# A four-layer graph network on one core: dense layers and batch norms with features on the partitions, node queries stored by group, weights and clears issued beside other work

## The chip, the core and the metric

The program runs on one NeuronCore of a Trainium2 chip. A core has TensorE (PE; the profile shows its weight loads apart, as PEld), VectorE (DVE), ScalarE (ACT), GpSimd (POOL) and SyncE (SP), each with a queue of its own, 16 DMA engines, and two on-chip memories: SBUF and PSUM, both with 128 partitions. PSUM is used here as eight banks of 512 f32 columns. The metric is the device time of one launch in microseconds; lower is better.

## What is computed

There are N = 6250 nodes with D = 64 features and E = 200000 edges, sorted by destination (in `src`, `dst`). Four message-passing networks run one after the other, each on a layer norm of the running sum x. The change touches the dense ends of the second and third:

```python
h = jnp.maximum(_layernorm(x, axis=-1), 0.0)      # second: weighted sum
agg = jax.ops.segment_sum(h[src] * edge_weight[:, None], dst, num_segments=n)
y = agg + h
y = relu(bn(y @ W1 + b1, gamma1, beta1))          # bn: mean and variance over all nodes
y = relu(bn(y @ W2 + b2, gamma2, beta2))
x = x + y

h = jnp.maximum(_layernorm(x, axis=-1), 0.0)      # third: attention, 8 heads of 16
q = h @ Wq
...                                               # logits q.k, softmax over each node's edges, sum of v: upd [N, 128]
out = h @ W_self + upd @ W_out
x = x + bn(out, gamma, beta)
```

The first network is three layers of log-sum-exp aggregation, the fourth three layers of graph attention. Everything is f32.

## The kernel before

Nodes are held in 49 tiles (`NT`) of 128, node on the partition: `x_sb` is `[128, 49, 64]`. Edges are held in 128 chunks, one to a partition, and walked column by column.
Each network has an **edge loop**. POOL issues one indirect DMA per column of 128 edges (line 685), PE or DVE work on the rows that arrive, DVE runs the segment scans, and SP stores the records. After the loop comes `collect` (from line 454): POOL gathers each node's last record, 49 indirect DMAs in seven groups (`SEVENTHS`); SP loads the 3.2 MB matrix `selection` into `select` (line 476) and then whatever is listed in `beside` (line 478); PE multiplies 49 times by `select` (line 507), **after waiting for `select` and for all of `beside`**, since both count on one semaphore, `loaded`; ACT copies 49 results (line 545) and only then does its part of the join; DVE joins each seventh (lines 1198 to 1200 in the weighted sum, 1479 to 1501 in the attention).

Then comes the **dense end**. `linear` takes four node tiles at a time (`GROUPS`): PE transposes them (line 416), ACT copies them out (line 435), PE multiplies (line 425), DVE adds the bias or copies (lines 443 to 447). `batch_norm` has PE multiply all 49 tiles by a matrix of ones twice, to get the sums over the nodes (line 1032: once of the values, once of the squares), with DVE passes over all 3136 columns before, between and after (lines 1040, 1041, 1047, 1048, 1050). The weighted sum runs `linear` and `batch_norm` twice and adds to `x_sb` (line 1213); the attention runs `linear` twice, `batch_norm` once, and adds (line 1561).

Round these stand: `load_weights` blocks (line 349), each waited for to the end; the block that stores `table` and `table_q` (line 363) between the query layer and the attention's edge loop; the load of `c_w` at the head of `edges_attention`; a clear of the record buffer `rec[1]` by DVE (line 1372), which stands ahead of the semaphore counts (line 1378) for which POOL's first gather waits; and `clear_by_first` (lines 332 and 337), which clears a DRAM table for the fourth network.

## Time and profile before

| what | us |
|---|---|
| three runs of the kernel | 18815.26, 18822.29, 18823.14 |
| median | 18822.29 |
| the profiled execution, its own time | 18814.93 |
| its span in the trace | 18813.2 |

The profiled execution is 7.4 us under the median. Busy shares of the span are PE 71%, POOL 70%, DVE 66%, ACT 12%. The page's slices show the stages one after the other: log-sum-exp to about 6730, the weighted sum to 8744, the attention to 13060, and three graph-attention layers to the end. The shares mix stages with different limits, so the views below are of stretches of the trace: busy time by stage, groups of instructions by line, and the timeline. All times in them are us from the span's start.

### The profile page before, as it was taken

The numbers are of one execution on the slowest core, as the hardware profiler recorded it, in microseconds if no ns is written. First come the engines' busy times: TensorE is split into PE (matmuls) and PEld (weight loads), VectorE is DVE, ScalarE is ACT, GpSimd is POOL, SyncE is SP. The second block draws the span as 40 slices with busy tenths as digits, with TensorE's granted clock in tenths as the row PEclk, the third lists the DMA queues.
The fourth block names the chain that finished last, engine by engine and source line by source line (L and its number), as shares of the span: only waits on it lengthen the run. The fifth ranks groups of instructions, "written<-read, shape, count | busy, mean of one in ns | idle before, by whom it ended". The sixth has DMA issues, their size and how long they took to land. (4 is left out here: it accounts for less than half of the span.)

```text
span 18813.2 us, 221894 instructions
## 1 busy us (share of the span) xinstructions
PE 13439.9 (71%) x68945; PEld 8580.3 (46%) x68945; DVE 12474.5 (66%) x36096; ACT 2220.2 (12%) x3853; POOL 13088.0 (70%) x13910
## 2 busy tenths in 40 slices
PE   4555435443555559996888988895799769986997
PEld 2223312222222235555777777774455535553554
DVE  5777656665666656663878888885566656665666
ACT  2222222222322310000000000000000000000000
POOL 5777577775777657772777777772777577757776
PEclk6555555555555578885999999996788778877887
DMA  2333233332333322222999999993222222222222
GB/s 83 125 112 125 96 104 119 120 126 83 120 124 128 114 72 67 68 68 68 235 246 236 241 242 237 244 241 79 61 69 69 60 62 70 69 61 58 69 72 67
DMA packets 780106, 2214.52 MB, mean 118 GB/s; under 512 B 328266, under 2 KB 341228, under 8 KB 727324
## 3 DMA queue, kind: packets, MB, share of 16 engines
q1 hardware_dynamic: 201964, 1030.36, 16.4%
q0 software_dynamic: 437184, 506.22, 13.6%
q10 hardware_dynamic: 140336, 670.41, 13.3%
q8 instruction: 297, 4.87, 0.1%
q14 instruction: 325, 2.66, 0.1%
HBM read 1338.30 MB, written 867.64 MB: 117 GB/s over the span
## 5 line engine op out<-in xcount | busy, mean ns | idle before, releaser
L685 POOL DMA_INDIRECT got<-table,index x6024 | 5759.5, 956 | 1816.6 <-issue 1816.1
L645 PE MATMUL banks<-hot,parts 128*128 128x512 bf16 x19200 | 4502.8, 399 | 507.0 <-DVE kept_half L672 507.0
L685 POOL DMA_INDIRECT got<-table_a,index x3960 | 3746.7, 946 | 1192.1 <-issue 1191.3
L1333 PE MATMUL banks<-c_w,zt 64*128 64x256 f32 x28224 | 3350.0, 390 | 90.2 <-DVE logit L1391 47.0
L645 PEld LDWEIGHTS banks<-hot,parts 128*128 128x128 bf16 x19200 | 1970.2, 103 | 3002.4 <-DVE kept_half L672 569.9
L758 PE MATMUL banks<-ea,w 64*128 64x256 f32 (+1 forms) x1600 | 945.6, 692 | 2896.0 <-ACT hid L874 2844.1
L1333 PEld LDWEIGHTS banks<-c_w,zt 64*128 64x128 f32 x28224 | 2734.1, 192 | 511.2 <-DVE logit L1391 88.8
L571 DVE COPY index<-src_i 128x49 int32 x224 | 49.0, 219 | 3179.7 <-DMA got<-table,index 2229.2
L685 POOL DMA_INDIRECT xg<-table,index x1568 | 1483.5, 946 | 782.0 <-issue 477.6
L758 PEld LDWEIGHTS banks<-ea,w 64*128 64x128 f32 x1600 | 393.3, 305 | 3404.2 <-ACT hid L874 2972.2
L685 POOL DMA_INDIRECT qg<-table_q,index x1568 | 1486.9, 948 | 477.9 <-issue 471.1
L779 PE MATMUL banks<-w,hid 128*128 128x256 f32 x3136 | 1632.3, 675 | 0.0
L658 PE MATMUL banks<-fold,kept_half 128*128 128x64 f32 x8192 | 1429.1, 356 | 70.7 <-ACT got L680 70.7
L658 PEld LDWEIGHTS banks<-fold,kept_half 128*128 128x128 f32 x8192 | 1384.0, 267 | 107.7 <-ACT got L680 92.2
L813 DVE TENSOR_TENSOR_SCAN rec<-banks,rec,got 128x49 f32<-128x49 f32 x5664 | 1204.2, 313 | 186.3 <-ACT got L895 186.3
L1678 DVE TENSOR_TENSOR_SCAN rec<-banks,rec,got 128x49 f32<-128x49 f32 x6144 | 1317.6, 298 | 3.4
L801 DVE TENSOR_TENSOR_SCAN rec<-banks,rec,got 128x49 f32<-128x49 f32 x6144 | 1305.3, 317 | 0.0
L672 DVE SCALAR_TENSOR_TENSOR kept_half<-half,halves,banks 128x512 f32<-128x512 f32 x1024 | 696.0, 743 | 900.6 <-PE banks L645 881.8
L1385 DVE TENSOR_TENSOR zt<-hc,banks 128x1152 f32<-128x1152 f32 x784 | 1065.4, 1359 | 308.9 <-PE banks L1321 185.3
L665 DVE TENSOR_SCALAR hot<-banks,lanes 128x512 bf16<-128x512 f32 x1792 | 1191.0, 744 | 17.2 <-PE banks L621 17.2
L779 PEld LDWEIGHTS banks<-w,hid 128*128 128x128 f32 x3136 | 918.1, 324 | 479.5 <-issue 341.4
L1426 DVE TENSOR_TENSOR_SCAN rec<-banks,rec 128x56 f32<-128x56 f32 x3712 | 884.1, 335 | 0.0
(351 smaller groups left out, 11542.3 us busy)
## 6 DMA issues: line engine op xcount, KB each, us to landing
hc<-in_edge ACTq DMA_DIRECT2D x1576, 288.0 KB
record<-rec SPq DMA_DIRECT2D x96, 3136.0 KB, 14.4
wg<-edge_net SPq DMA_DIRECT2D x392, 512.0 KB
record<-rec SPq DMA_DIRECT2D x96, 1617.0 KB, 5.8
edge_net<-net_out ACTq DMA_DIRECT2D x64, 2048.0 KB
record<-rec SPq DMA_DIRECT2D x29, 4032.0 KB, 18.9
got<-table,index POOLq DMA_INDIRECT x6024
edge_net<-net_out ACTq DMA_DIRECT2D x32, 2176.0 KB
```

The costliest lines, as they stand in the source:

```text
L645: last = nc.tensor.matmul(bank[w][:, :], self.parts[:, k, j:j + 2, :].rearrange("p j f -> p (j f)"), self.hot[g][:, u, :], start=u == 0 an ...
L658: last = nc.tensor.matmul(self.rows[:, t * D:(t + 1) * D], self.kept_half[g][:, w, t * P:(t + 1) * P], fold[:, :], start=w == 0, stop=w == ...
L665: v.tensor_scalar(self.hot[g][:, u, :], self.code[g], lanes[:, u:u + 1], None, ALU.is_equal).then_inc(self.hot_ready.sem, 1)
L685: nc.gpsimd.indirect_dma_start(where[:, t, :], None, source, bass.IndirectOffsetOnAxis(ap=index[:, t:t + 1], axis=0)).then_inc(filled, 16)
L758: nc.tensor.matmul(hid_bank[:, 0:w * P], w1[:, :], ea[:, c:c + w, :].rearrange("k c e -> k (c e)"), start=True, stop=True).then_inc(net_hi ...
L779: last = nc.tensor.matmul(out_bank[:, k * 2 * O:(k + 1) * 2 * O], hid[g % 2][:, k * P:(k + 1) * P], w2[:, :], start=False, stop=k == w - 1)
L801: last = v.tensor_tensor_scan(now[:, :, f], flags, got[b][:, :, f], past[:, T - 1, f:f + 1], ALU.add, ALU.max)
L813: last = v.tensor_tensor_scan(now[:, :, D + f], fall[:, :, k], got[b][:, :, f], past[:, T - 1, D + f:D + f + 1], ALU.mult, ALU.add)
L1333: last = nc.tensor.matmul(product[p % 2][:, c, :], zt[p % 2][c * D:(c + 1) * D, k, :], c_w[c * D:(c + 1) * D, k, :], start=k == 0, stop=k ...
L1385: v.tensor_tensor(zt[p % 2][:, :, :], sh[p % AHEAD], along(xt[p % 2], S), ALU.mult).then_inc(z_ready.sem, 1)
L1426: last = v.tensor_tensor_scan(now[:, :, o], fall[:, :, o // DH], now[:, :, o], past[:, T2 - 1, o:o + 1], ALU.mult, ALU.add)
L1678: last = v.tensor_tensor_scan(now[:, :, f], fall[:, :], got[b][:, :, f], past[:, T - 1, f:f + 1], ALU.mult, ALU.add)
```

## The change

`linear` and `batch_norm` of the two dense ends are replaced by two functions, `weighted_network` and `attention_network`, one block each. A pair of node tiles (128 nodes, 2 x 64 features) is transposed at once into `[128, 128]`: the 64 features of both tiles on the partitions, nodes on the columns. 25 pairs make 3200 columns (`WIDE`), worked in six chunks of 512 and one of 128 (`CHUNKS`). The weight matrix stands twice on the diagonal of a 128 x 128 stationary matrix and the nodes stream past. Biases, gamma and beta become one number per partition. The sums over the nodes become DVE reductions along the columns; `fold`, now twice 64 wide, adds the two halves by a matmul of one column. Squares and the normalising pass are ACT activations with a bias and a scale per partition. The second dense layer works on the first's output as it stands; at the end the columns are transposed back and added to `x_sb`.

```diff
+WIDE = P * (NT + 1) // 2
+CHUNKS = [(c, min(512, WIDE - c)) for c in range(0, WIDE, 512)]
...
+            def statistics(self, v, n, gamma, beta):
...
+                for k, (c, w) in enumerate(CHUNKS):
+                    rows, valid = (slice(0, P), w) if k + 1 < len(CHUNKS) else (slice(0, D), TAIL)
+                    v.wait_ge(self.moved.sem, n * len(CHUNKS) + k + 1)
+                    last = v.tensor_reduce(self.sums[rows, 0, k:k + 1], self.y[rows, c:c + valid], X, ALU.add)
+                self.link(v, last)
+                v.tensor_reduce(self.total[:, 0:1], self.sums[:, 0, :], X, ALU.add).then_inc(self.summed.sem, 1)
+                v.wait_ge(self.folded.sem, 2 * n + 1)
+                v.tensor_scalar(self.col[:, 0:1], bank[7][:, 0:1], -1.0 / N, None, ALU.mult).then_inc(self.centred.sem, 1)
+                for k, (rows, cols) in enumerate(self.pieces):
+                    v.wait_ge(self.squared.sem, n * len(self.pieces) + k + 1)
+                    last = v.tensor_reduce(self.sums[rows, 1, k:k + 1], self.squares[rows, cols], X, ALU.add)
...
+            def normalise(self, s, n, out, func):
+                s.wait_ge(self.centred.sem, n + 1)
+                for rows, cols in self.pieces:
+                    s.activation(self.squares[rows, cols], self.y[rows, cols], ACT.Square, bias=self.col[rows, 0:1]).then_inc(self.squared.sem, 1)
+                s.wait_ge(self.varied.sem, n + 1)
+                s.activation(self.col[:, 2:3], self.col[:, 1:2], ACT.Sqrt).then_inc(self.rooted.sem, 1)
+                s.wait_ge(self.scaled.sem, n + 1)
+                for c, w in CHUNKS:
+                    s.activation(out[:, c:c + w], self.y[:, c:c + w], func, bias=self.col[:, 5:6], scale=self.col[:, 4:5]).then_inc(self.normed.sem, 1)
...
-                        pe.wait_ge(loaded.sem, loaded.base + 16 * (1 + len(beside)))
+                        pe.wait_ge(loaded.sem, loaded.base + 16)
...
+                        if by_group is not None:
+                            for n, (g0, m) in enumerate(GROUPS):
+                                sp.wait_ge(vec.sem, vec.base + n + 1)
+                                sp.dma_start(nodes(by_group)[:, g0:g0 + m, :], dst[:, g0:g0 + m, :]).then_inc(stored.sem, 16)
...
-                        v.memset(rec[1][:, :, :], 0.0).then_inc(tails[1].sem, 1)
+                        v.memset(rec[1][:, T2 - 1, :], 0.0).then_inc(tails[1].sem, 1)
...
+                        with nc.Block() as block:
+                            @block.sync
+                            def _(sp):
+                                sp.dma_start(wq[:, :], a["L2_gnn_Wq"]).then_inc(loaded.sem, 16)
+                                for c in range(2):
+                                    for m, name in enumerate(("Cqk", "Cv")):
+                                        sp.dma_start(c_w[c * D:(c + 1) * D, :, m * O:(m + 1) * O],
+                                                     a[f"L2_gnn_{name}_s"].rearrange("(s d) o -> d s o", d=D)).then_inc(c_w_here.sem, 16)
+                                sp.wait_ge(loaded.sem, loaded.base + 16)
+                            @block.gpsimd
+                            def _(g):
+                                g.memset(rec[1][:, :, :], 0.0)
...
+                        linear(q[:, :, :], h_sb, wq[:, :], D, O, whole=(table, h_sb), by_group=table_q)
...
-        clear_by_first()
-        graph_attention_layers()
```

What `beside` held is now waited for by SP alone, at the block's end. The weighted sum's matrices and columns move from `load_weights` into its `collect`; only the edge weights stay in the load ahead. The attention's `collect` takes, beside the table and its own weights, the clear of `by_first` and the twelve loads of the fourth network; three memsets for it (128, 256 and 1617 columns) stand ahead of it on DVE. `c_w` is loaded in the block that loads `wq`, and PE waits for it ahead of the edge loop. The helper for the one-hot columns keeps one set of semaphores for its four uses, with a base added to each wait.

PE in the weighted sum's dense end, before: the head of the first `linear` and the first `batch_norm` (`turned` is the transposed group, `mid` its product; `linear` goes on in this manner for 13 groups):

```order
L416 MATMUL banks<-ident,hc 64x128 x8
L425 MATMUL banks<-w,turned 128x64 x4
L416 MATMUL banks<-ident,hc 64x128 x4
...
L425 MATMUL banks<-w,turned 128x64 x5
L407 UNCONDITIONAL_BRANCH
L1025 UNCONDITIONAL_BRANCH
L1032 MATMUL banks<-mid,ones 128x64 x48
L1032 MATMUL banks<-mid,ones_last 128x64
L1032 MATMUL banks<-hc,ones 128x64 x48
L1032 MATMUL banks<-hc,ones_last 128x64
```

and now the whole of that dense end from its last two chunks on (`rows_wide` holds the transposed pairs, `diagonal` the weights, L1053 is `fold`):

```order
L1134 MATMUL banks<-ident,collected 128x128
L1139 MATMUL banks<-rows_wide,diagonal 128x512
L1139 MATMUL banks<-rows_wide,diagonal 128x128
L1053 MATMUL banks<-total_col,fold 128x1 x2
L1143 MATMUL banks<-rows_wide,diagonal 128x512 x6
L1143 MATMUL banks<-rows_wide,diagonal 128x128
L1053 MATMUL banks<-total_col,fold 128x1 x2
L1110 MATMUL banks<-ident,rows_wide 128x128 x25
L1125 UNCONDITIONAL_BRANCH
```

The two passes by `ones` are gone, and the second layer has no transposes of its own.

SP between the weighted sum's `collect` and the attention's edge loop, before:

```order
L349 DMA wq<-in_L_gnn_Wq 64x128
L345 UNCONDITIONAL_BRANCH
L360 UNCONDITIONAL_BRANCH
L363 DMA table<-hc 128x49x64
L363 DMA table_q<-q_nodes 128x49x128
L359 UNCONDITIONAL_BRANCH
L346 UNCONDITIONAL_BRANCH
L349 DMA c_w<-in_L_gnn_Cqk_s 64x9x128
```

and now:

```order
L1682 DMA wq<-in_L_gnn_Wq 64x128
L1685 DMA c_w<-in_L_gnn_Cqk_s 64x9x128
L1685 DMA c_w<-in_L_gnn_Cv_s 64x9x128
L1685 DMA c_w<-in_L_gnn_Cqk_s 64x9x128
L1685 DMA c_w<-in_L_gnn_Cv_s 64x9x128
L1679 UNCONDITIONAL_BRANCH
L396 UNCONDITIONAL_BRANCH
L399 DMA table<-hc 128x49x64
L403 DMA table_q<-q_nodes 128x4x128 x12
L403 DMA table_q<-q_nodes 128x128
```

The loads of `c_w` went ahead of the query layer, and the one store of `table_q` became thirteen inside it.

## Rows read from the trace of the kernel before

**Rows 1.** Busy time by stretch; the first line names the columns.

```profile
core 0: us, PE busy (x) PEld busy (x) DVE busy (x) ACT busy (x) POOL busy (x), PEclk, DMA share, GB/s
...
8548.00:8645.00 97.00, 78.35 (x347) 71.08 (x348) 22.07 (x22) 7.62 (x14) 0.00 (x0) 0.50 0.00 1
...
9800.00:12800.00 3000.00, 2692.60 (x22161) 2171.57 (x22161) 2479.66 (x6360) 43.79 (x73) 2248.79 (x2375) 0.96 0.97 240
...
12956.00:12966.00 10.00, 9.31 (x86) 8.99 (x85) 3.11 (x8) 4.14 (x8) 0.00 (x0) 1.00 0.00 0
...
8584.00:8605.00 21.00, 20.73 (x98) 20.77 (x98) 0.00 (x0) 0.00 (x0) 0.00 (x0) 0.50 0.00 1
```

**Rows 2.** Groups by line on POOL: busy us, mean ns, idle before, releaser.

```profile
L685 POOL DMA_INDIRECT qg<-table_q,index x1568 | 1486.9, 948 | 477.9 <-issue 471.1 <-DVE logit L1391 6.7
L685 POOL DMA_INDIRECT xg<-table,index x1568 | 1483.5, 946 | 782.0 <-issue 477.6 <-DVE primed L1378 304.4
...
L192 POOL MEMSET ident<- 128x128 f32 x1 | 0.2, 205 | 0.0
```

**Rows 3.** Timeline of the weighted sum's dense end: start, length, instruction, idle before.

```profile
8545.09 0.62 DVE L1200 TENSOR_TENSOR hc<-collected,hc 128x448 f32<-128x448 f32 x1
8548.36 1.89 PE L416 MATMUL banks<-ident,hc 128*64 128x128 f32 x8 [36.77 <-PEq L473]
...
8560.73 1.06 PE L416 MATMUL banks<-ident,hc 128*64 128x128 f32 x4
...
8740.21 3.43 DVE L1213 TENSOR_TENSOR x_sb<-x_sb,hc 128x3136 f32<-128x3136 f32 x1 [0.30 <-PEq L1024]
```

**Rows 4.** Groups by line and shape on ACT and DVE: what sizes cost there.

```profile
L887 ACT ACTIVATE banks<-rec 128x1470 f32<-128x1470 f32 x160 | 227.3, 1421 | 1756.9 <-DVE rec L801 1756.9
L435 ACT ACTIVATE turned<-banks 64x512 f32<-64x512 f32 x96 | 56.6, 591 | 284.8 <-PE banks L416 284.8
...
L1662 DVE TENSOR_REDUCE got<-scored 128x8 f32<-128x512 f32 x96 | 66.0, 688 | 3.3
L1668 DVE TENSOR_TENSOR banks<-rec 128x1 f32<-128x1 f32 x96 | 16.2, 168 | 3.3
```

**Rows 5.** Timeline of PE: a 256-column product, and the attention's first `linear`.

```profile
4000.27 2.08 PE L779 MATMUL banks<-w,hid 128*128 128x256 f32 x4
...
12951.83 1.06 PE L425 MATMUL banks<-w_out,turned 128*128 128x64 f32 x8
```

**Rows 6.** Timeline of DVE at the load of the weighted sum's weights.

```profile
6741.77 3.42 DVE L374 TENSOR_REDUCE stat<-x_sb 128x49 f32<-128x3136 f32 x1 [11.37 <-PEq L345]
```

**Rows 7.** Timeline of DVE from the weighted sum's end to the attention's edge loop.

```profile
8746.44 3.42 DVE L374 TENSOR_REDUCE stat<-x_sb 128x49 f32<-128x3136 f32 x1 [2.80 <-PEq L345]
...
8804.88 0.89 DVE L447 COPY q_nodes<-banks 128x512 f32<-128x512 f32 x2 [1.66 <-PE banks L425]
...
8835.50 0.43 DVE L1368 MEMSET logit<- 128x448 f32 x1 [29.73 <-PEq L345]
...
8838.86 6.78 DVE L1372 MEMSET rec<- 128x8064 f32 x1 [1.63 <-issue]
```

**Rows 8.** Timeline of both `collect` stages: weighted sum, then attention.

```profile
8479.87 0.33 SPq L476 DMA_DIRECT2D select<-selection  x1
...
8490.45 21.14 PE L507 MATMUL banks<-chain,select 128*128 128x64 f32 x98 [8.96 <-DMA select<-selection]
...
12856.72 0.33 SPq L476 DMA_DIRECT2D select<-selection  x1
...
12878.70 14.69 PE L507 MATMUL banks<-chain,select 128*128 128x144 f32 x98 [16.99 <-DMA vecs<-in_L_gnn_beta]
...
12944.99 1.94 PE L416 MATMUL banks<-ident,collected 128*128 128x128 f32 x8 [51.60 <-PEq L473]
```

**Rows 9.** Timeline of DVE from the attention's end to the fourth network.

```profile
13056.59 3.43 DVE L1561 TENSOR_TENSOR x_sb<-x_sb,hc 128x3136 f32<-128x3136 f32 x1 [0.55 <-PEq L1024]
...
13075.74 3.42 DVE L374 TENSOR_REDUCE stat<-x_sb 128x49 f32<-128x3136 f32 x1 [13.64 <-PEq L345]
```

More of the change, by code:

```diff
@@ new lines, in pair_tiles, with turn_bank, tiles_back @@
+        def pair_tiles(k):
+            c, w = CHUNKS[k]
+            return range(2 * c // P, 2 * (c + w) // P, 2)
+        def turn_bank(n):
+            return bank[7 - n % 2]
+        def tiles_back(pe, norm, wide_rows, n, back):
+            for k, (c, w) in enumerate(CHUNKS):
+                pe.wait_ge(norm.normed.sem, n * len(CHUNKS) + k + 1)
+                for at in range(0, w, P):
+                    last = nc.tensor.transpose(bank[k][:, at:at + P], wide_rows[:, c + at:c + at + P], ident[:, :])
+                last.then_inc(back.sem, 1)
@@ L1026, in _ @@
                     def _(pe):
-                        for k, what in enumerate((src, dst)):
-                            if k == 1:
-                                pe.wait_ge(vec.sem, vec.base + 3)
-                            for j in range(NT):
-                                last = nc.tensor.matmul(bank[k][:, 0:D], (ones_last if j == NT - 1 else ones)[:, :], what[:, j, :],
-                                                        start=j == 0, stop=j == NT - 1)
-                            last.then_inc(mm.sem, 1)
+                        pe.wait_ge(cleared.sem, 1)
@@ new lines, in _ @@
+                        norm.fold(pe, 0)
+                        for k, (c, w) in enumerate(CHUNKS):
+                            pe.wait_ge(norm.normed.sem, k + 1)
+                            nc.tensor.matmul(bank[k][:, 0:w], diagonal[:, 1, :], rows_wide[:, c:c + w], start=True, stop=True).then_inc(norm.made.sem, 1)
+                        norm.fold(pe, 1)
+                        tiles_back(pe, norm, rows_wide, 1, back)
+                    @block.scalar
+                    def _(s):
+                        for n in range(len(CHUNKS) + 1):
+                            if n < len(CHUNKS):
+                                c, w = CHUNKS[n]
+                                s.wait_ge(turned.sem, n + 1)
+                                s.activation(rows_wide[:, c:c + w], turn_bank(n)[:, 0:w], ACT.Copy).then_inc(copied_rows.sem, 1)
+                            if n >= 1:
+                                norm.move(s, 0, n - 1, cols[:, 0:1])
+                        norm.normalise(s, 0, rows_wide, ACT.Relu)
+                        for k in range(len(CHUNKS)):
+                            norm.move(s, 1, k, cols[:, 3:4])
+                        norm.normalise(s, 1, rows_wide, ACT.Relu)
@@ new lines, in _, with edges_weighted_sum @@
+                        for k in range(len(CHUNKS) - 2, len(CHUNKS)):
+                            norm.move(s, 0, k, None)
+                        norm.normalise(s, 0, final, ACT.Identity)
+                    @block.vector
+                    def _(v):
+                        v.memset(h_rows[:, NT, :], 0.0).then_inc(cleared.sem, 1)
+                        norm.statistics(v, 0, cols[:, 0:1], cols[:, 1:2])
+                        add_tiles(v, back)
+        def edges_weighted_sum(rec, weight, diagonal):
@@ L1266, in pairs_joined @@
                     return i * CP + (p + 1 + PRIMED)
-                load_weights([(c_w[c * D:(c + 1) * D, :, m * O:(m + 1) * O], a[f"L2_gnn_{name}_s"].rearrange("(s d) o -> d s o", d=D))
-                              for c in range(2) for m, name in enumerate(("Cqk", "Cv"))])
                 with nc.Block() as block:
```

329 lines of the change are left out of this document (206 added, 123 removed).

## The prediction

> **What bounds the kernel now.** I read the busy time by stretch first. The edge loops fill nearly all of the 18813 us and have POOL at 75% or more; in the attention's loop the 3136 gathers stand back to back, with only 0.3 us of issue between them (477.6 + 471.1 us over 3136) and 6.7 us of waiting for DVE [rows 1, 2]. So that loop lasts as long as POOL issues, and whatever lets POOL's first gather start earlier shortens the kernel in full. The loops themselves are not touched: same instructions on every engine, only semaphore numbers differ. What the change touches are the stretches between them, where one engine works at a time. There nothing is hidden: in the stretch 8548 to 8645 PE is busy 78 of 97 us at clock 0.50 (1.2 GHz) and DVE 22 us, one after the other [rows 1]. So I cost those stretches as chains, against the profiled execution (18814.9 us, 7.4 under the median), and shift the result by 7.4.
>
> **Weighted sum, dense end.** Now: from PE's first transpose at 8548.36 to the end of the add to x_sb at 8743.64, 195.3 us [rows 3]. The wait of 2.7 us ahead of it (8545.71 to 8548.36) stays. The new chain, step by step:
> - Prices. A transpose: four take 1.06 us of which the last shows its own 0.42, so 0.21 each at the low clock [rows 3]. A product with 512 moving columns: four instructions of 256 columns (two products, since an f32 product is two instructions) take 2.08 us, about 0.48 each; doubling the columns gives 0.95, so 1.9 us a product [rows 5]. ACT: 0.59 us for 512 columns and 1.42 for 1470, so about 1.0 for 1024. DVE: 0.69 for a reduction of 512, so about 1.2 for 1024, and 0.17 for one column [rows 4].
> - Layer 1: 25 transposes (5.3 us), six products and a short one (11.9), 1.0 for the first copy: 18.2 us with the clock low throughout. ACT's two passes a chunk (1.2 us) and DVE's 0.7 lie beside.
> - Mean: last move 0.3, reductions 0.4, the one-column matmul with its hop 0.5, scaling 0.2: 1.4 us.
> - Variance: three squares of 1.0 us on ACT with DVE's three reductions of 1.2 behind them (4.7), the short piece and the total 0.4, matmul 0.45, root 0.3, five one-column steps on DVE 1.15: 7.0 us.
> - Layer 2: first normalised chunk 0.65, then products alone, 11.9: 12.5 us with the clock low. Mean and variance again 8.4. Then transposes back behind ACT's normalising, 5.3 + 0.65 + last hops and add 0.95: 6.9.
>
> With the clock low throughout this is 18.2 + 8.4 + 12.5 + 8.4 + 6.9 = 54.4 us. **Which clock?** The attention's first linear, with transposes and products that use all 128 rows, was granted the full clock some 6 to 7 us after PE started: eight products took 1.06 us at 12951.83, and the stretch 12956 to 12966 shows 1.00 (2.4 GHz) [rows 1, 5]. Against it stands the pass by `ones`: 98 products, also with 128 rows, PE busy 20.7 of 21 us, granted 0.50 all through [rows 1]; those move 64 columns a load. The new products move 512 columns and so are more like the attention's loop, which holds 0.96 [rows 1]. I take the high clock after 6 us in each layer: layer 1 then is 1 + 6 + 11.2/2 = 12.6, layer 2 0.65 + 6 + 5.9/2 = 9.6, and the transposes back stay low. Sum 45.9 us, a gain of 149.4; with the low clock it is 140.9.
>
> The Trainium skill says in "TensorE: Matmul & The Clock Gate", Part 1, "What's actually happening", that the throttled clock is the default and that sustained PE activity releases it. Taken so plainly, PE at 99% busy in the pass by ones would have been released, and the trace shows that it was not; by the rule the new layers are released surely, by that row they may not be. That is the second rival below.
>
> **Attention, dense end.** Now 12944.99 to 13060.02, 115.0 us [rows 8, 9]. New: 74 transposes (15.7 us), 18 wide products (34.2) and two short ones (1.0), 1.0 for the first copy: 52 us low. With the high clock after 6 us: 1 + 6 + 45/2 = 29.5, and 2.4 more for places where PE waits for ACT's copy of the third transposed tile (0.4 a chunk): 31.9. Mean and variance 8.4; the table load ahead of the root (1.3) lies beside DVE's reductions. Back 6.9. Sum 47.2, a gain of 67.8; with the low clock 67.3, a gain of 47.7.
>
> **Weights of the weighted sum.** DVE waited 11.4 us for nine loads [rows 6]. The edge weights alone remain. Bounds: the load of one small matrix holds DVE 2.8 us [rows 7]; nothing saved is 11.4. The 0.8 MB at 240 GB/s, which the attention's loop moves [rows 1], adds 3.3 to 2.8: 6.1, a gain of 5.3. The sixteen small loads now stand behind `select` in `collect`, under 60 us of gathers, and cost nothing.
>
> **Query layer and start of the attention's loop.** From DVE's last copy (8805.77) to the next block's first memset (8835.50) the stores and the c_w load took 29.7 us [rows 7]. Now only the last small store remains, priced like the small load: 2.8 and 0.4 for the block's end, a gain of 26.5. The clear of `rec[1]`, 6.8 us ahead of POOL's first gather [rows 2, 7], leaves DVE and goes to POOL, into the block that waits for wq. It isn't hidden there. The bounds for 8064 columns on POOL are DVE's 6.8 us [rows 7] and 63 times POOL's 0.205 for 128 columns, 12.9 [rows 2]; I take 6.8, since so short an instruction is mostly fixed cost. With 0.6 for the block's ends that is 7.4 against 2.8 of the load: +4.6 there, -6.7 here, a gain of 2.1; at the upper bound it is a loss of 4.0.
>
> **The attention's `collect`.** PE's 49 products waited 17.0 us for the last of `beside` and started 22.0 us after `select` was issued; in the weighted sum, with nothing beside, 10.6 us after [rows 8]. All loads are in one queue, so `select` comes first: 11.4 us earlier. ACT must finish all 49 copies before its part of the join, and DVE's seven joins follow back to back to 12944.68, so DVE's end moves with ACT; the gathers would be bound only 3 to 4 us later. The three new memsets (2001 columns, at DVE's 6.78 us for 8064) cost 1.7: a gain of 9.7.
>
> **Clear and loads of the fourth network.** From the add's end (13060.02) to DVE's next reduction (13075.74) 15.7 us [rows 9]; 0.5 remains. Gain 15.2. The loads lie under the join; if that cover were gone they would cost about this again.
>
> **Sum.** 149.4 + 67.8 + 5.3 + 26.5 + 2.1 + 9.7 + 15.2 = 276.0 us. 18814.9 - 276.0 = 18538.9, and with 7.4 to the median **18546 us**.
>
> **The rivals.**
> 1. The forecast, 18530 to 18565. For it: every term replaces a chain measured here by a shorter one of the same engines.
> 2. The clock stays at 1.2 GHz in the new layers. It costs 8.5 + 20.1 us: 18575. For it the pass by ones, against it the first linear of the attention.
> 3. The loads don't hide: `select` shares its queue's bandwidth with the table, the clear and the twelve loads behind it (-9.7 of the gain), POOL's memset is at its upper bound (+6.1), thirteen stores end later than the linear by 10 us. Together 26: 18572. Against it: `select` moves before the rest was issued [rows 8].
> 4. The hops are cheaper than I have them, and the high clock comes at once in all three layers: about 15 to 25 less, 18525.
> 5. **Slower than before.** The attention's loop runs at a DMA share of 0.97 while POOL issues back to back [rows 1, 2]. If the transfers became the bound there, its 3136 gathers would have to go from 1.25 to over 1.34 us each (276 / 3136 = 0.09) before the gain is gone; at 1.40 the kernel is near 19010. Nothing that the loop moves is changed, so this needs an effect of where tensors now lie in memory. PE waits for gathered rows now and then already, which is all that speaks for it.
> 6. The change doesn't do what it says: a shared semaphore keeps one of the old waits. Each is a term of the sum above, 10 to 26 us: 18556 to 18572, inside the range.
>
> **How the numbers follow.** Forecast 0.64, clock low 0.15, loads not hidden (with case 6) 0.11, cheaper hops 0.07, slower 0.02, no change 0.01. The likeliest case gives 18546. For 8 in 10 the range takes in the forecast, the low clock and the unhidden loads singly, and both together (18546 + 28.6 + 26 = 18601) at its upper end; at the lower end case 4 and a little more: 18518 to 18600. A measurement of this kernel can tell 0.2% (38 us) from no change; all cases but the last two are beyond it. Faster 0.97, same 0.01, slower 0.02.
>
> **What would show it.** In the profile after: the weighted sum's dense end about 46 us long and the attention's 47, the products of 512 columns at about 0.95 us an instruction at first and half of that after some 6 us; the memset on POOL about 6.7 us with DVE idle beside it; the multiplication by `select` 10 to 11 us after its issue in both collects; DVE going on at once after the last add; the attention's edge loop as long as before (about 3950 us from first to last gather). It is wrong if an edge loop's length changes by more than 5 us, if the squares or the normalising pass on ACT take much over 1 ns a column, or if PE stays at 0.50 through the wide products.

## The result, and the profile after

| kernel, first job | median of its runs | profiled execution | its span |
|---|---|---|---|
| before | 18820.94 us (18815.26 to 18823.14) | 18814.93 | 18813.2 |
| changed | 18542.04 us (18535.56 to 18543.07) | 18535.56 | 18533.8 |

The ratio is 0.9852, with a 95% interval of 0.9834 to 0.9869. The forecast was 18546, its range 18518 to 18600. The two profiled executions differ by 279.4 us, and the forecast's sum was 276.0. Cut at the same events, the two traces add up as follows (differences of start times in the two timelines):

| stretch | before | changed | difference |
|---|---|---|---|
| start to the add that ends the log-sum-exp layers | 6730.40 | 6723.13 | -7.3 |
| load of the weighted sum's weights | 11.37 | 4.85 | -6.5 |
| its edge loop, to `collect`'s first gather | 1738.76 | 1736.53 | -2.2 |
| its `collect`, to PE's first transpose | 67.83 | 69.20 | +1.4 |
| its dense end | 195.28 | 44.07 | -151.2 |
| add to the layer norm (block of wq, clear on POOL) | 2.80 | 7.43 | +4.6 |
| layer norm and query layer | 59.33 | 59.33 | 0 |
| DVE's last copy to POOL's first gather | 40.86 | 5.62 | -35.2 |
| 3136 gathers | 3925.79 | 3931.06 | +5.3 |
| last gather to the copy of `last_rec` | 83.14 | 85.38 | +2.2 |
| that copy to PE's first transpose of the dense end | 89.43 | 81.30 | -8.1 |
| attention's dense end | 115.03 | 45.11 | -69.9 |
| add to the fourth network's layer norm | 15.72 | 0.31 | -15.4 |
| the fourth network | 5737.5 | 5740.5 | +3.0 |

The touched stretches (the ones of the prediction's terms) give -281.7 us and the rest +2.4, with single ones up to 7.3 either way. What makes most of those is a finding of its own, below. One of the rest isn't quite untouched: the weighted sum's `collect` has sixteen loads more in it. It was 67.8 us in the one profile of the kernel before and 68.1 to 70.0 in the thirteen profiles with the loads. No run takes them out again, so whether this 1 us or so is theirs stays open.

**The dense ends.** The weighted sum's in the timeline of the changed kernel (start, length, instruction, idle before), against [rows 3]:

```profile
8533.71 1.97 PE L1134 MATMUL banks<-ident,collected 128*128 128x128 f32 x8 [37.94 <-DVE collected L1163]
8535.51 2.07 PE L1139 MATMUL banks<-rows_wide,diagonal 128*128 128x512 f32 x2
...
8538.15 1.02 PE L1139 MATMUL banks<-rows_wide,diagonal 128*128 128x512 f32 x2
...
8539.21 0.69 ACT L1062 ACTIVATE y_wide<-banks,cols 128x512 f32<-128x512 f32 x1 [0.27 <-PE banks L1139]
...
8546.62 3.50 ACT L1091 ACTIVATE squares<-y_wide,norm_col 128x1024 f32<-128x1024 f32 x4 [1.49 <-DVE norm_col L1074]
8547.80 3.64 DVE L1077 TENSOR_REDUCE sums<-squares 128x1 f32<-128x1024 f32 x4 [1.22 <-ACT squares L1091]
...
8554.38 7.68 PE L1143 MATMUL banks<-rows_wide,diagonal 128*128 128x512 f32 x14 [2.11 <-ACT rows_wide L1096]
...
8572.06 4.65 PE L1110 MATMUL banks<-ident,rows_wide 128*128 128x128 f32 x25 [2.11 <-ACT rows_wide L1096]
...
8575.76 2.01 DVE L1118 TENSOR_TENSOR x_sb<-x_sb,banks 128x512 f32<-128x512 f32 x4 [0.16 <-PE banks L1110]
```

The same two instructions of 512 columns last 2.07 us at first and 1.02 from the second chunk on: the clock rose 4.3 us after PE's start. After that ACT's two passes a chunk (0.60 + 0.69) set the pace. The windows view shows the clock coming and going with each layer (columns as in [rows 1]; PE's granted clock is the third number from the right):

```profile
8533.00:8546.00 13.00, 10.78 (x39) 6.30 (x39) 4.57 (x10) 7.81 (x14) 0.00 (x0) 0.81 0.00 1
8546.00:8554.00 8.00, 0.97 (x4) 0.80 (x4) 4.75 (x11) 4.19 (x6) 0.00 (x0) 0.64 0.00 0
8554.00:8564.00 10.00, 7.99 (x16) 3.67 (x16) 4.25 (x8) 8.31 (x14) 0.00 (x0) 0.77 0.00 0
...
12760.00:12777.00 17.00, 15.67 (x68) 8.83 (x67) 2.74 (x4) 8.05 (x16) 0.00 (x0) 1.00 0.00 0
```

The last line is the attention's dense end, where PE is the bound: busy 15.67 of 17 us at the full clock. First PE's multiplication by `select` in the attention's `collect`, then the last seventh of the join, the start and the end of the dense end and what comes next, against [rows 8, 9]:

```profile
12680.73 14.45 PE L509 MATMUL banks<-chain,select 128*128 128x144 f32 x98 [5.89 <-DMA select<-selection]
```

```profile
12739.78 0.22 DVE L1634 TENSOR_TENSOR carried<-carried,nocarry 128x56 f32<-128x56 f32 x1 [0.84 <-DMA collected<-record,last_i]
...
12747.90 1.11 PE L1197 MATMUL banks<-ident,h_rows 128*128 128x128 f32 x4 [52.72 <-DVE h_rows L1221]
...
12783.05 1.28 ACT L1093 ACT_TABLE_LOAD   x1
...
12791.00 2.01 DVE L1118 TENSOR_TENSOR x_sb<-x_sb,banks 128x512 f32<-128x512 f32 x4 [0.17 <-PE banks L1110]
12793.32 3.42 DVE L361 TENSOR_REDUCE stat<-x_sb 128x49 f32<-128x3136 f32 x1 [0.30 <-PEq L1176]
```

PE's products now wait for `select` alone; the last seventh of the join (first row of the second fence) waits for its gathers, by 0.84 us; the table load lies under DVE's reductions; DVE goes on 0.3 us after the add.

**From the weighted sum to the attention's loop**, against [rows 7], first the block of wq, then the start of the loop:

```profile
8578.02 0.47 SPq L1682 DMA_DIRECT2D wq<-in_L_gnn_Wq  x1
8578.04 6.82 POOL L1691 MEMSET rec<- 128x8064 f32 x1 [50.69 <-POOLq L1125]
...
8585.20 3.42 DVE L361 TENSOR_REDUCE stat<-x_sb 128x49 f32<-128x3136 f32 x1 [7.43 <-PEq L1679]
```

```profile
8647.28 0.43 DVE L1523 MEMSET logit<- 128x448 f32 x1 [2.75 <-PEq L395]
...
8650.16 0.95 POOL L692 DMA_INDIRECT xg<-table,index  x1 [65.30 <-DVE primed L1533]
...
8675.14 0.68 PE L1475 MATMUL banks<-ident,xg 128*128 128x128 f32 x2 [25.94 <-DMA qg<-table_q,index]
```

POOL's memset lasts as long as DVE's did (6.82 against 6.78 us) and POOL's first gather comes 8.2 us earlier after the block's first memset (2.9 against 11.1). One row raised a doubt: PE's first turn comes 27.9 us after that memset, and 27.6 before, so the first consumer did not start earlier, and the 3136 gathers took 5.3 us longer than before. Was the head start paid back inside the loop?

### The profile page after: what moved, and what is told of

It reads as the page before. It is cut to its first block and busy times, and to the rows that moved or that the text cites. A ratio compares the mean times of both kernels' runs of the same rounds, so it can differ in the third digit from the quotient of the medians.

```text
span 18533.8 us, 219518 instructions
## 1 busy us (share of the span) xinstructions
PE 13216.7 (71%) x67614; PEld 8389.1 (45%) x67998; DVE 12423.4 (67%) x36095; ACT 2239.6 (12%) x3882; POOL 13108.6 (71%) x13911
## 3 DMA queue, kind: packets, MB, share of 16 engines
q8 instruction: 289, 4.73, 0.1%
## 5 line engine op out<-in xcount | busy, mean ns | idle before, releaser
L652 PE MATMUL banks<-hot,parts 128*128 128x512 bf16 x18816 | 4447.1, 398 | 537.9 <-DVE kept_half L679 497.2
```

The lines of the kernel that those rows point to most:

```text
L652: last = nc.tensor.matmul(bank[w][:, :], self.parts[:, k, j:j + 2, :].rearrange("p j f -> p (j f)"), self.hot[g][:, u, :], start=u == 0 an ...
```

## The experiments

The experiments ran in three jobs, each on a chip of its own (1 to 4, 5 to 8, 9 to 12). In the first job and these three the kernel before had medians of 18820.9, 18838.3, 18799.0 and 18808.4 us. So whole kernels are compared within a job, and stretches between traces. Three terms were not undone one by one, and rest on the two timelines alone: the weighted sum's dense end, the load of its weights, and the clear and loads of the fourth network.

**1. The clear back on DVE.** Tests that doubt.

```diff
-                            @block.gpsimd
-                            def _(g):
-                                g.memset(rec[1][:, :, :], 0.0)
...
-                        v.memset(rec[1][:, T2 - 1, :], 0.0).then_inc(tails[1].sem, 1)
+                        v.memset(rec[1][:, :, :], 0.0).then_inc(tails[1].sem, 1)
```

> Undoes one part: the clear of the whole of rec[1] (8064 columns) goes back from POOL in the block that loads wq to DVE at the start of the attention's loop. Theory A, the loop lasts as long as POOL issues: the block of wq loses 4.6 us (7.4 to 2.8) and POOL's first gather comes 8.2 us later (2.9 to 11.1 us after the block's first memset), so the kernel is 3.6 us slower than the changed kernel, about 18546, and the 3136 gathers take 3931 us as they do there. Theory B, the head start is paid back inside the loop (the changed kernel's gathers took 3931.1 us from first to last against 3925.8 before): the gathers take 3926 again, the kernel is 1 to 5 us faster than the changed one, 18537 to 18541. Theory C, those 5.3 us are chance of the run: then the 3136 gathers differ by some us between kernels in no order, and A holds.

Measured: 18560.71 us (18543.45 to 18566.32), 277.6 under before. Timeline of DVE:

```profile
8598.52 3.42 DVE L361 TENSOR_REDUCE stat<-x_sb 128x49 f32<-128x3136 f32 x1 [4.16 <-PEq L1679]
...
8660.60 0.43 DVE L1523 MEMSET logit<- 128x448 f32 x1 [2.74 <-PEq L395]
...
8663.96 6.78 DVE L1527 MEMSET rec<- 128x8064 f32 x1 [1.63 <-issue]
```

The block of wq is 3.27 us shorter (7.43 to 4.16, not 2.8: c_w's four loads are issued there too), POOL's first gather 8.25 us later. The gathers took 3932.1 us, as in the changed kernel. The changed kernel itself, run again in experiment 5, took 3927.0 us with the head start. So the head start is kept, the clear's place is worth 5.0 us by these stretches, and theory B falls. The whole times are too coarse for it: 277.6 us under before here, 278.9 for the changed kernel in the first job. What differed was the mean length of a gather, which changes from execution to execution: 946.5 to 949.2 ns in fourteen profiles, in no order of the kernels. Two groups of the by-line view, of the changed kernel and of experiment 2 (busy, mean ns, idle before, as in [rows 2]):

```profile
L692 POOL DMA_INDIRECT qg<-table_q,index x1568 | 1489.5, 950 | 477.9 <-issue 466.6 <-DVE logit L1546 11.3
L692 POOL DMA_INDIRECT xg<-table,index x1568 | 1486.0, 948 | 542.9 <-issue 477.6 <-DVE primed L1533 65.3
```

```profile
L697 POOL DMA_INDIRECT qg<-table_q,index x1568 | 1488.0, 949 | 477.9 <-issue 467.2 <-DVE logit L1551 10.7
L697 POOL DMA_INDIRECT xg<-table,index x1568 | 1482.0, 945 | 513.5 <-issue 477.6 <-DVE primed L1538 36.0
```

PE's first turn comes 27.9 us after the loop's first memset whether POOL starts 2.9 or 11.1 us after it: the trace names the gathered rows (`qg`) as what it waits for, so it is late because its rows are, not because POOL is. In a loop that lasts as long as POOL issues that costs nothing.

**2. The clear under the linear.** Same block as above removed, and in the query layer's `linear`:

```diff
+                    @block.gpsimd
+                    def _(g):
+                        if clear is not None:
+                            g.memset(clear, 0.0)
```

> The clear of rec[1] stays on POOL, but is issued in the block of the query layer's linear (35 us, POOL idle) and not in the block that waits for wq. Both theories: the block of wq lasts 2.8 us in place of 7.4, POOL's first gather still comes 2.9 us after the loop's first memset; 4.6 us faster than the changed kernel, about 18537. A rival: the memset slows DVE's copies out of PSUM beside it, up to 7 us longer linear, then no gain. It should be visible in the linear's length (34.8 us from first to last product).

Measured: 18547.22 us (18523.06 to 18550.77), 291.0 under before. The block of wq takes 4.16 us, the linear 34.8 as before, the first gather comes 2.9 us after the loop's first memset as in the changed kernel: 3.27 us gained by stretches, not 4.6, since the load is 4.16 us with c_w's issues behind it. Against experiment 1 the stretches give 11.5 us less (8.25 and 3.27), the medians 13.5; the rest is within the spread of the runs.

**3. One wait for all loads again.**

```diff
                         pe.wait_ge(loaded.sem, loaded.base + 16)
+                        if beside:
+                            pe.wait_ge(beside_here.sem, beside_here.base + 16 * len(beside))
```

> Undoes one part: in collect PE waits again for every load that stands beside select, in the weighted sum (17 loads) and in the attention (21). My step: ACT's copies are what the join waits for, so both move. The attention's products then start when the last of the 20 other loads has landed; issue alone of them takes SP 28 us after select (12670.4 to 12698.7), so about 32 us after select instead of 10.9: 21 us later, and the join's end moves with it by 20 (its last seventh waits for its gathers by 0.8 us now, so nothing is caught back): 18562 with the attention alone. In the weighted sum the join waits for the gathers, which end 62 us after they start; there the wait costs 0 to 5 us. Sum 18560 to 18567. Rival, that gathers are the bound and ACT's copies have slack of over 10 us: 18550 or less.

Measured: 18574.29 us (18560.03 to 18583.02), 264.0 under before. PE in the attention's `collect`:

```profile
12709.81 10.45 PE L511 MATMUL banks<-chain,select 128*128 128x144 f32 x60 [28.25 <-DMA vecs<-in_L_gnn_b]
```

PE's products came 33.2 us after `select`, in place of 10.9, and the stretch from the first gather to the join's end was 99.2 us against 77.1: 22.1 us, all of it passed on. (There are 22 loads beside `select`; I had counted 20.) In the weighted sum it stayed at 69.1 us against 68.9: nothing, as the gathers are the bound. In the kernel before, from the first gather to PE's first transpose were 87.6 us, 10.2 more than in the changed one (77.4): that is what the wait had cost; with the new loads beside it, it would cost 22. Separating it is what lets those loads hide.

**4. Stores after the linear.**

```diff
-                        linear(q[:, :, :], h_sb, wq[:, :], D, O, whole=(table, h_sb), by_group=table_q)
+                        linear(q[:, :, :], h_sb, wq[:, :], D, O)
+                        store_nodes([(table, h_sb), (table_q, q[:, :, :])])
```

> Undoes one part: the table of h_sb and the queries are stored by one block after the linear, as before, and not group by group inside it; c_w still loads early. Theory A (the stores in the linear are hidden but for the last small one): the block of stores took 17.5 to 20 us before of the 29.7 between DVE's last copy and the loop, now 2.75 stand there; with the block about 19 to 21 us: the kernel is 17 us slower, 18559. Rival: the thirteen stores inside the linear slow it, or the transfers left over delay the first gathered rows (PE's first turn came 27.9 us after the loop's first memset in the changed kernel and 27.6 before, though POOL began 8.2 us earlier); then undoing costs less than 14 us and the first turn comes 20 us after the first memset.

Measured: 18567.59 us (18562.52 to 18570.13), 270.7 under before. DVE idles 18.97 us in place of 2.75 ahead of the loop:

```profile
8677.19 0.43 DVE L1523 MEMSET logit<- 128x448 f32 x1 [18.97 <-PEq L346]
```

That is 16.2 us, theory A. The linear is 34.8 us long with and without the thirteen stores in it. In the whole times, experiment 2 of the same job is 20.4 us faster, and the stretches give 19.5 (16.2 and 3.27). PE's first turn came 26.4 us after the first memset and not 20, so the stores inside the linear are not what delays it.

**5. The changed kernel again**, beside the next three.

> The changed kernel once more, as the base for the three beside it, and as a test of what varies by itself. Expected: the stretches that the change does not touch differ from the first profile by chance (the products of the three log-sum-exp layers took 17.5 to 24.5 us each in six profiles, the mean gather of the attention 947 to 949 ns); the touched ones agree with it: weighted sum's dense end 43 to 45.5 us, attention's 44 to 45.5, 2.5 us from DVE's last copy to the loop's first memset and 3.1 on to the first gather, 7.4 us from the add to the layer norm.

Measured: 18518.90 us (18516.12 to 18524.55), 280.1 under before. Touched stretches: weighted dense end 44.5, attention's 45.1, 2.7 + 2.9 us from DVE's last copy to the loop's first memset and on to the first gather, and 7.4 us, as expected.

**6. Products of 128 columns.** In the weighted sum (the attention alike, with the pieces as the outer loop):

```diff
-                                nc.tensor.matmul(bank[n - 1][:, 0:w], diagonal[:, 0, :], rows_wide[:, c:c + w], start=True, stop=True).then_inc(norm.made.sem, 1)
+                                for at in range(0, w, P):
+                                    last = nc.tensor.matmul(bank[n - 1][:, at:at + P], diagonal[:, 0, :], rows_wide[:, c + at:c + at + P], start=True, stop=True)
+                                last.then_inc(norm.made.sem, 1)
```

> Changes one size: each product with 512 moving columns in both dense ends becomes four with 128 (the attention's in an order that ends one group before it starts the next, so its weights are loaded again for each). Theory A, it is the transposes and products with all 128 rows that get the high clock, whatever their width: PE's granted clock rises 3 to 7 us after its start as in the changed kernel; a transpose of 128 columns shows a pitch of 0.11 us at the high clock, so a product about 0.25 and four about 1.0 against 0.87: weighted 44 to 46 us (ACT's 1.30 us a chunk still hides them), attention 45.1 + 7 x 3 x 0.15 = 48 us. Theory B, my prediction's second rival, short products keep it at 0.50 as in the pass by ones: weighted 53 us, attention 67 us.

Measured: 18514.06 us (18507.04 to 18524.86), against 18518.90 for the changed kernel: no difference. Dense ends 43.3 and 45.3 us. The clock rose 3.3 and 5.4 us after PE's start. Theory A; even the 3 us more that I expected in the attention are not there.

**7. Idle products that keep PE busy.**

```diff
+                    for _ in range((5, 2)[k]):
+                        nc.tensor.matmul(bank[6][:, 0:512], ident[:, :], busy, start=True, stop=True)
...
+                            pe.wait_ge(vec.sem, vec.base + (6 if online else 3) + 6 * vec_steps)
+                            for _ in range(4 if online else 1):
+                                nc.tensor.matmul(bank[0][:, 0:512], ident[:, :], select[:, 0:512], start=True, stop=True)
```

> Adds work that nothing needs: products of ident and 512 columns of x_sb into a free bank while PE would wait: one (weighted sum) or four (attention) beside the last seventh of the join, and five and two behind the two folds of each batch norm. Theory: PE's low clock at the start of each layer is what is left to gain: layer 2 of the weighted sum took PE 7.7 us where ACT's moves alone need 4.8, the transposes back 4.65, the attention's first chunks at the low clock cost 3 us. Gain 2.5 + 0.5 in the weighted sum (41 us) and 3 + 0.5 in the attention (41.5): 6 us in all, 18536 on the scale of the first job. Rival: the clock is not granted for them, then each filler lasts 1.9 us, five of them 9.5 where 5 are free: 3 to 8 us slower in each statistics stage, 20 us in all.

Measured: 18507.01 us (18501.34 to 18527.83), 11.9 under the changed kernel, with runs that overlap its own (18516.12 to 18524.55). PE in the weighted sum's layer 2 and ahead of the attention's dense end:

```profile
8539.18 4.54 PE L1060 MATMUL banks<-x_sb,ident 128*128 128x512 f32 x10
...
8547.10 5.64 PE L1150 MATMUL banks<-rows_wide,diagonal 128*128 128x512 f32 x14 [0.29 <-ACT rows_wide L1102]
```

```profile
12717.03 6.18 PE L514 MATMUL banks<-select,ident 128*128 128x512 f32 x8 [42.69 <-DVE collected L1661]
```

Layer 2's fourteen instructions took 5.64 us in place of 7.68, and the weighted dense end 41.8 us, 2.8 less. The attention's was 44.1, 1.0 less: the four products ended 3.7 us before it began and the clock had fallen again. A part of the expected 6 us: 3.8 by the stretches.

**8. The attention's dense end as before**: `linear` twice, batch norm by `ones`, add.

```diff
-                attention_network(h_rows, upd, own_diagonal, out_halves, cols)
+                linear(tmp[:, :, :], upd[:, :, 0:O], w_out[:, :], O, D)
+                linear(total[:, :, :], h_sb, w_self[:, :], D, D, add_to=tmp[:, :, :])
+                batch_norm(agg, total[:, :, :], tmp[:, :, :], vecs[:, 0, :], vecs[:, 1, :], False)
```

> Undoes one part: the attention's dense end is the old one (two linears by row groups, batch norm by ones, add), all else stays, its loads beside the join too. It should be as long as before, 115 us from PE's first transpose to the add's end, against 45.1: 70 us slower than the changed kernel; with the two memsets that it does not need 0.4 less, so 69.5. If it comes out at less than 60, something else than the dense end itself brought part of the attention's gain.

Measured: 18579.97 us (18568.80 to 18597.88), 61.1 slower than the changed kernel in the same job. The old dense end took 104.0 us here (12734.91 to 12838.93), not 115.0. The missing 11 us are clock, and the windows view shows where (here, then in the profile of before):

```profile
12760.00:12777.00 17.00, 16.52 (x121) 13.76 (x120) 4.89 (x12) 5.59 (x10) 0.00 (x0) 0.95 0.00 1
12777.00:12800.00 23.00, 21.14 (x98) 20.98 (x98) 1.68 (x2) 1.28 (x1) 0.00 (x0) 0.50 0.00 0
```

```profile
12966.00:12990.00 24.00, 23.76 (x109) 18.97 (x108) 3.82 (x9) 5.46 (x10) 0.00 (x0) 0.56 0.00 1
```

The same second linear ran at 0.95 here and at 0.56 there. In both the pass by `ones` ran at 0.50. Here the clock had been high until 1.9 us before that pass began, and fell during the last products of the second linear.

**9. The changed kernel once more**, beside the last three.

> The changed kernel as the base for the three beside it: 279 to 281 us under the kernel before in this job too (280.1 in the last one, 278.9 in the first).

Measured: 18520.94 us (18502.86 to 18522.51), 287.5 under before, outside the 279 to 281 expected. Its dense ends took 44.3 and 44.7 us, as in the other profiles. So even the difference of two kernels in one job moves by some 9 us from job to job (278.9, 280.1, 287.5).

**10. Products of 64 columns**: `P` becomes `D` in the pieces of experiment 6.

> One size again: the products of both dense ends in pieces of 64 moving columns, as the pass by ones has them. With 128 the granted clock rose as with 512. Prices: eight instructions of such products (four products) last 1.00 us at the high clock in a log-sum-exp linear and 1.81 at the low one, so a product of 512 columns now is about 2.0 or 3.6 us. Theory A, the width has no part in it: high clock from about 4 to 7 us on; weighted 50 to 58 us, attention 65 to 75 us; together 35 us slower than the changed kernel. Theory B, with 64 columns the clock stays low through the products: weighted about 73 us, attention 95 to 105; together 80 to 90 us slower.

Measured: 18569.66 us (18566.43 to 18579.56), 48.7 slower than the changed kernel. Here both theories hold, each in one place: 72.8 us for the weighted dense end, 61.8 for the attention's. The windows of the two:

```profile
8518.00:8553.00 35.00, 27.23 (x129) 26.63 (x127) 9.19 (x19) 12.17 (x20) 0.00 (x0) 0.50 0.00 1
8553.00:8563.00 10.00, 9.37 (x44) 9.37 (x45) 1.37 (x2) 5.75 (x9) 0.00 (x0) 0.50 0.00 0
...
12757.00:12762.00 5.00, 4.98 (x23) 4.38 (x24) 0.00 (x0) 2.61 (x5) 0.00 (x0) 0.50 0.00 0
12763.00:12800.00 37.00, 35.42 (x313) 34.24 (x313) 3.43 (x5) 10.22 (x20) 0.00 (x0) 1.00 0.00 1
```

In the attention twenty transposes of 128 columns stand ahead of the first product; the clock rose behind them and then stayed up through 64-column products. In the weighted sum eight transposes stand ahead and the clock never rose in either layer. So short products were not granted the clock in the one place, and did not lose it once granted in the other. Why, the runs don't show. It isn't the share of transposes or idle time of PE alone: a chunk has four transposes to sixteen product instructions in layer 1 and twelve to forty-eight in the attention, and PE was busy for 20 of 20 us from 8522 to 8542 in layer 1, at 0.50. What is left are the twenty transposes in a row at the head and the different weights.

**11. Four edits that should beat the changed kernel.**

```diff
+        weighted_sum_layer([(wq[:, :], a["L2_gnn_Wq"])])
...
+                        for tile, source in early:
+                            sp.dma_start(tile, source).then_inc(c_w_here.sem, 16)
...
+                        if zeros:
+                            sp.wait_ge(zeroed.sem, len(zeros))
...
+                        for tile in zeros:
+                            v.memset(tile, 0.0).then_inc(zeroed.sem, 1)
```

> Four edits on the changed kernel: wq is loaded beside the weighted sum's join; c_w under the query layer's linear; the clear of rec[1] on POOL under the same linear; the attention's three memsets stand inside collect's block on DVE, with the loads beside select behind them. The 7.43 us from the last add to the layer norm become 0.3 (-7.1); select and the first gather after last_rec's copy come 2.05 us earlier (3.26 to 1.2, 3.95 to 1.9) and the join's end with them. Sum 9.2 us faster than the changed kernel. Rival: c_w's four loads or the clear delay the stores of the queries under the linear, so that more than 2.5 us stand between DVE's last copy and the loop; or DVE's chain in collect, 1.9 us later, delays PE's products with select (10.9 us after select now), then the join keeps its end and 2 us are lost again.

Measured: 18516.86 us (18508.47 to 18522.00) against 18520.94 in the same job. DVE behind the last add, and SP and POOL behind the copy of `last_rec`:

```profile
8582.13 3.42 DVE L362 TENSOR_REDUCE stat<-x_sb 128x49 f32<-128x3136 f32 x1 [0.30 <-PEq L1137]
...
12658.69 0.23 DVE L1698 COPY last_rec<-rec 128x144 f32<-128x144 f32 x1 [11.49 <-PEq L1437]
...
12659.85 0.33 SPq L484 DMA_DIRECT2D select<-selection  x1
...
12660.54 0.95 POOL L496 DMA_INDIRECT collected<-record,last_i  x1 [84.87 <-POOLq L1711]
```

Each edit did what was expected of it: 0.30 in place of 7.43, 1.16 and 1.85 in place of 3.26 and 3.95, still 2.7 and 2.9 us ahead of the loop, PE's products 11.1 us after `select`. That is 9.2 us of stretches. The medians show 4.1, and the runs overlap (18502.86 to 18522.51 against 18508.47 to 18522.00): in whole times it isn't told from no change.

**12. The same with idle products**, six (attention) and seven (weighted sum) beside the last seventh; the edit against experiment 7.

```diff
-                            for _ in range(4 if online else 1):
+                            for _ in range(6 if online else 7):
```

> The kernel beside it with the idle products of the earlier experiment, now seven (weighted sum) and six (attention) beside the last seventh of the join, so that they last until the dense end begins; in the earlier one the four ended 3.7 us before it and the clock fell again. Weighted sum's dense end 41 us (41.8 there), attention's 41.5 in place of 44.1: 6.5 us faster than the kernel beside it, 15.7 than the changed one. Rival: they run over the end of the join by 1 to 3 us each, then nothing is gained by the longer row.

Measured: 18516.12 us (18496.69 to 18520.41). The attention's dense end is down to 42.4 us: the clock was high 4.1 us before it began and stayed. The weighted sum's was 43.5, no better than 41.8 with one product: the seven ended 4.1 us before it, the clock had fallen 0.9 us before it, and rose again 5.9 us after its start (3.4 in experiment 7). In whole times it can't be told from number 11 either.

## Why the prediction was right

It was right in its mechanism and in nearly every term, and the total is 3.4 us off in the profiled execution (forecast 276.0, measured 279.4). That it is so close is in part luck: the terms add up to 281.7, 5.7 off, stretches that the change doesn't touch moved by up to 7 us by themselves, and the clock's behaviour, on which 28.6 us hung, had one row for it and one against.

| term | forecast | measured | by which row or run |
|---|---|---|---|
| weighted dense end | 149.4 (195.3 to 45.9) | 151.2 (to 44.1) | timeline above |
| attention's dense end | 67.8 (115.0 to 47.2) | 69.9 (to 45.1) | timeline; 61 in experiment 8 |
| weights of the weighted sum | 5.3 | 6.5 | DVE waits 4.84 |
| query layer, stores, c_w | 26.5 | 27.0 | 29.73 to 2.75; experiment 4: 16.2 of it |
| clear of `rec[1]` | 2.1 | 3.6 | 8.2 - 4.6; experiment 1 |
| attention's `collect` | 9.7 | 8.1 | 89.4 to 81.3; experiment 3 |
| clear and loads of the fourth network | 15.2 | 15.4 | 15.72 to 0.31 |
| sum | 276.0 | 281.7 | untouched stretches +2.4 |

- **Dense ends.** Step by step for the weighted sum, forecast then measured: layer 1 12.6, 11.4; mean 1.4, 1.5; variance 7.0, 6.9; layer 2 9.6, 9.3; mean and variance 8.4, 8.4; back 6.9, 6.6. The clock was taken to rise after 6 us in each layer; it did after 4.3 and, in layer 2, 4.1 us. For the attention it was 5.6 us, and layer with mean took 31.6 us (33.3 forecast). The price of an instruction of 512 columns, 0.95 us, was a little high: in layer 2 they follow each other by 0.85 us at the low clock and 0.43 at the high one.
- **Which clock.** The rival of the low clock (0.15) did not come. Its only evidence, the pass by `ones`, was a row read rightly (it stayed at 0.50 again) but put down to its 64 columns. The row beside it spoke against that already: the first linear's products, which got the clock, move 64 columns too (128x64 in [rows 5]). Experiment 6 shows that pieces of 128 columns get the clock, experiment 10 that 64 columns can go either way. The rule of the Trainium skill ("TensorE: Matmul & The Clock Gate", Part 1, "What's actually happening") that sustained activity releases the clock is borne out by the wide products and by the idle products of experiment 7, and not by the 64-column layers of experiment 10's weighted sum, nor by the pass by `ones`.
- **The clear.** The size was off, not the reason. I took the block of wq at 2.8 us without the clear; it is 4.16 with c_w's four loads issued in it, so POOL's memset costs 3.3 and not 4.6 there, and 1.4 go with those loads. The head start was 8.2 rather than 6.7 since the issue gap of 1.63 us went with the memset. POOL's price of 6.8 us was right.
- **The attention's `collect`.** "The gathers would be bound only 3 to 4 us later" failed by a little. The last seventh waits for its gathers already, by 0.84 us, and the gathers themselves start 2.1 us later than before behind the three memsets, of which I had priced 1.7. So the 8.1 are 10.2 gained by the separate wait less 2.1 for the memsets. What I hadn't seen is the other side: with 22 loads beside `select` the old wait would have cost 22 us.
- **Stores, loads, fourth network.** As forecast. The cover holds for the stores under the linear (34.8 us either way) and for the loads under the attention's join (PE's products 10.9 us after `select`, as in the weighted sum); under the weighted sum's join there is the open 1 us named above.
- **An error that did not show.** The 115.0 us from which the attention's gain was counted were those of one execution; another had 104.0 for the same code. With that trace in hand I would have forecast some 11 us less gain, still inside the range.

Two of its signs of being wrong came up to the letter and were not it. An edge loop was to change by no more than 5 us: the attention's 3136 gathers took 5.3 us longer (3925.8 to 3931.1; the 3950 named in the prediction was too high from the start), but the same changed kernel took 3927.0 in experiment 5, so that is chance. And ACT was not to take much over 1 ns a column: normalising took 4.73 us for 3200 columns, 1.5 ns each. It showed in no total, since the stretch back to `x_sb` was priced by PE's transposes at the low clock (6.9 us) and took 6.6.

The slower rival, a DMA-bound loop, didn't come: a gather stays at 947 to 949 ns with 0.30 us of issue between two.

## What to carry to other kernels

Where engines take turns, put features on the partitions and use wide moving operands: statistics become one reduction and one column per chunk, and a layer's products are 14 instructions where 98 stood. A shared semaphore hides its price until more is hung on it; give the transfer that the next step needs its own. Work moved to an idle engine still needs a block that is long for another reason: behind a short load the clear showed 3.3 us, under the linear none.

## What was unexpected of the hardware

**The same code is granted the clock at other times.** The products of a log-sum-exp layer's linear took between 17.5 and 24.5 us in the fourteen profiles, for one instruction stream; the clock rose 6.8 to 21.5 us after PE's start. The second one, in the two profiles of the first job (PE; groups of 4 or 8, before, then changed):

```profile
4504.14 1.06 PE L416 MATMUL banks<-ident,hc 128*128 128x128 f32 x4
...
4507.42 1.00 PE L425 MATMUL banks<-w_l,turned 128*128 128x64 f32 x8
```

```profile
4490.53 1.81 PE L424 MATMUL banks<-w_l,turned 128*128 128x64 f32 x8
...
4494.40 1.00 PE L424 MATMUL banks<-w_l,turned 128*128 128x64 f32 x8
```

The products began at about 4488 in both; the clock rose near 4507 in the one and near 4493 in the other: 24.50 against 17.64 us. Over the three layers the difference is 8.1 us, which covers the 7.3 us by which the untouched first part differs. With the gather's 2 or 3 ns (3136 of them are 8 us) it goes far to explain why runs of one kernel lie 20 us apart in a job, and why 9 us of improvement can be read in the trace but not in the times. It doesn't explain the jobs: without those three linears the first part took 6664 to 6674 us in the profiles of the first two jobs and 6650 to 6656 in the last two, and no run shows why.

**Linears with 64 rows never got it.** The products of every `linear` that uses 64 rows took 33.5 us (query layer 34.8) in every profile, but for the attention's old second one, which began at the high clock of the 128-row one ahead of it, lost it after 4 us in the profile of before and held it for 19 in experiment 8. This was only seen, not tried.
